# Six of eight key products moved into the norm behind the experts, with mask work, banks of inverse roots and context loads

**Trace summary.** One profiled execution on the slowest core, in us unless ns is written; L12 is line 12 of the kernel. 1 busy time (PEld: TensorE's weight loads), 2 busy tenths in 40 slices (PEclk: granted clock), 3 DMA queues, 4 the chain that ended last, 5 costly groups with the idle time before them and its releaser, 6 DMA issues.

```text
span 2896.0 us, 41803 instructions
## 1 busy us (share of the span) xinstructions
PE 2776.4 (96%) x18525; PEld 1961.6 (68%) x18525; DVE 1175.9 (41%) x1747; ACT 979.7 (34%) x1467; POOL 279.6 (10%) x275
## 2 busy tenths in 40 slices
PE   8999999998999999999999999999999999999898
PEld 3457447446677578888888876788778878864432
DVE  4354354346742443333333334433442442443511
ACT  3243223125443344434434422424422432431310
POOL 1110110113003000000000001111011011000000
PEclk9999999999999999999999999999999999999899
DMA  8963994872022132222222220011001001013198
GB/s 354 376 254 135 364 353 180 345 281 85 0 76 85 48 114 102 100 90 102 98 92 102 96 99 30 23 46 49 27 23 48 27 23 48 27 67 146 42 422 350
DMA packets 61971, 385.60 MB, mean 133 GB/s; under 512 B 6192, under 2 KB 10544, under 8 KB 32352
## 3 DMA queue, kind: packets, MB, share of 16 engines
q1 hardware_dynamic: 27072, 190.58, 17.6%
q0 software_dynamic: 29776, 188.15, 16.9%
q10 hardware_dynamic: 4944, 4.20, 0.4%
HBM read 377.64 MB, written 5.26 MB: 132 GB/s over the span
## 4 chain that ended last, share of the span: by engine, by line
PE 81%; DVE 5%; DMA 3%; ACT 2%; POOL 1%; issue 1%; ACTq 0%; DVEq 0%; POOLq 0%
PE PS L445 11%; PE PS L446 11%; PE PS L447 11%; PE PS L651 3%; PE PS L1941 3%; PE PS L1922 3%; PE PS L1984 3%; PE PS L1942 3%; PE PS L1943 3%; PE PS L1924 3%; PE PS L1923 3%; PE PS L311 3%; PE PS L622 3%; PE PS L1962 2%; PE PS L1300 2%; DMA ring<-in_experts 2%
## 5 line engine op out<-in xcount | busy, mean ns | idle before, releaser
L2162 DVE TENSOR_TENSOR RB<-PS,rows 128x512 f32<-128x512 f32 x104 | 71.9, 691 | 387.9 <-PE PS L1943 387.9
L445 PE MATMUL PS<-H_high,W_high 128*128 128x512 f32 x576 | 224.8, 390 | 2.1 <-DVE rstd L1567 2.1
L445 PE MATMUL PS<-X_high,W_high 128*128 128x512 f32 x576 | 224.5, 390 | 1.3 <-DVE X_low L1259 1.3
L446 PE MATMUL PS<-H_low,W_high 128*128 128x512 f32 x576 | 224.8, 390 | 0.0
L447 PE MATMUL PS<-H_high,W_part 128*128 128x512 f32 x576 | 224.6, 390 | 0.0
L447 PE MATMUL PS<-X_high,W_part 128*128 128x512 f32 x576 | 224.1, 389 | 0.0
L446 PE MATMUL PS<-X_low,W_high 128*128 128x512 f32 x576 | 224.1, 389 | 0.0
L1202 ACT ACTIVATE W_high<-ring 128x2048 fp32r<-128x2048 f32 x72 | 136.9, 1914 | 252.4 <-PE PS L447 252.4
L1206 DVE TENSOR_TENSOR W_part<-ring,W_high 128x2048 fp32r<-128x2048 f32 x63 | 147.0, 2333 | 183.8 <-ACT W_high L1202 183.8
L1245 DVE TENSOR_TENSOR H_low<-T,H_high 128x512 fp32r<-128x512 f32 x144 | 99.4, 690 | 206.2 <-ACT H_high L1232 206.2
L2067 ACT ACTIVATE RC<-PS,vec 128x384 f32<-128x384 f32 (+2 forms) x128 | 76.1, 594 | 288.2 <-PE PS L1924 288.2
(11 more groups left out here) (396 smaller groups left out, 5492.9 us busy)
## 6 DMA issues: line engine op xcount, KB each, us to landing
ring<-in_experts SPq DMA_DIRECT2D x83, 1024.0 KB, 4.8
ring<-in_tiles SPq DMA_DIRECT2D x39, 1024.0 KB, 4.8
RC<-in_ctxN POOLq DMA_DIRECT2D x24, 1536.0 KB, 10.9
RA<-in_ctxT POOLq DMA_DIRECT2D x20, 1536.0 KB, 7.1
T<-in_ctxN POOLq DMA_DIRECT2D x24, 1024.0 KB, 15.3
RA<-in_ctxT POOLq DMA_DIRECT2D x12, 1666.0 KB, 13.6
RB<-in_ctxT POOLq DMA_DIRECT2D x12, 1666.0 KB, 14.6
RB<-in_ctxT POOLq DMA_DIRECT2D x12, 1536.0 KB, 10.4
```

Of the source, the lines that this page charges most:

```text
L445: pe.matmul(ps, a, xh, start=start, stop=False)
L446: pe.matmul(ps, a, xl, start=False, stop=False)
```

**Starting point.**

| | us |
|---|---|
| median of 3 runs | 2900.99 (2897.29 to 2907.21) |
| the profiled execution's own time | 2897.97 |
| its span | 2896.0 |
| TensorE busy | 2776.4 (96%) |
| VectorE / ScalarE / GpSimd busy | 1175.9 / 979.7 / 279.6 |
| chain that ended last: TensorE | 81% |
| mean granted TensorE clock | 0.982 of full speed |

**Task.**

```python
x = x + _L0_xattn_ref(_layernorm(x), ctx_1024, ...)  # stage 1: 3 rounds over the context, GRU
x = x + _L0_attn_ref(_layernorm(x), ...)             # stage 2: state-space scan, feed-forward
x = x + _L0_ffn_ref(_layernorm(x), ...)              # stage 3: conv, attention, 8 experts
x = x + _L1_xattn_ref(_layernorm(x), ctx_1024, ctx_1024, mask, ...)  # stage 4
x = x + _L1_attn_ref(_layernorm(x), ...)             # stage 5: causal attention
x = x + _L1_ffn_ref(_layernorm(x), ...)              # stage 6: routed experts

# end of stage 3
y = einsum(h, w2) + b2; moe_out = einsum(probs, y)
x = layernorm(x + moe_out, ln2_g, ln2_b)
# stage 4
q = (query @ Wq + bq)...; k = (key @ Wk + bk)...; v = (value @ Wv + bv)...
scores = where(mask, q k^T / sqrt(32), neg); w = softmax(scores); out = (w v) @ Wo + bo
```

**Change tried.** Six of stage 4's first eight key products are issued inside stage 3's second norm, in place of its filler matmuls; the high and low parts of the key weights and the context's first half are made earlier. The mask's conversion and reduction move from the start of stage 4 into the last expert. The norms of stages 4 and 5 spread mean and inverse root into banks 2 to 5 instead of 0 to 3. In stage 2 the first norm's inverse root goes to banks 4 to 7, and the other one is spread after the first lag product. In stage 1, rounds 2 and 3, a part of the context is loaded in column halves as each half of the buffer comes free, and one further load waits for an earlier step; two buffers swap places. The diff, cut (the moved `key_columns` and the semaphores' names are left out):

```diff
-        GH = [part("G_high0", "RA", 0), part("G_high1", "RA", 1)]
-        SLH, SLL = part("state_high", "RA", 2), part("state_low", "T1")
+        GH = [part("G_high0", "RA", 0), part("G_high1", "RA", 2)]
+        SLH, SLL = part("state_high", "RA", 1), part("state_low", "T1")
...
-                order += [(n, AT[n]) for n in SMALL if n.startswith(f"s{st}.")]
+                order += [(f"s{st}.{w}", AT[f"s{st}.{w}"]) for w in (("wk", "wq", "wv", "wo") if st == 4 else ("wq", "wk", "wv", "wo"))]
...
-        def norm_pe(pe, at, tag, x, after, n=10):
-
-            norm_mean(pe, at, tag, x, after)
+        def norm_pe(pe, at, tag, x, after, n=10, k0=0, squared=TS[5]):
+
+            norm_mean(pe, at, tag, x, after, k0)
             turn_over(pe, at, 5)
-            norm_squares(pe, at, tag, TS[5])
+            norm_squares(pe, at, tag, squared)
             turn_over(pe, at, 5)
-            norm_scale(pe, at, tag)
+            norm_scale(pe, at, tag, k0)
             turn_over(pe, at, n)
 
...
-        def norm_act(act, at, tag, eps, xc):
+        def norm_act(act, at, tag, eps, xc, squared=TS[5], ahead=None):
 
             act.activation(unread[:, :], C["ident"][:, 0:1], ACT.Sqrt).then_inc(*at.step())
             for c in range(KC):
                 act.wait_ge(*at.done(f"{tag}.centred.{c}"))
-                act.activation(TS[5][:, c, :], xc[:, c, :], ACT.Square).then_inc(*at.step(f"{tag}.square.{c}"))
+                act.activation(squared[:, c, :], xc[:, c, :], ACT.Square).then_inc(*at.step(f"{tag}.square.{c}"))
+            if ahead:
+                ahead()
             norm_root(act, at, tag, eps)
 
...
+                def freed_columns(h):
+                    m0 = HALF[h][0] * P
+                    c0, c1 = SCOLS[h][0]
+                    pool.wait_ge(*at.done(f"{L}.S{h}.0.first"))
+                    for u in (0, 1):
+                        pool.dma_start(CT1[u][h][:, :, c0:c1], t["ctxT"][2 + u, :, :, m0 + c0:m0 + c1])\
+                            .then_inc(*at.load(f"ctxT_loaded{u}{h}", f"{L}.ct{h}.{u}.1"))
+                    c0, c1 = SCOLS[h][1]
+                    pool.wait_ge(*at.done(f"{L}.S{h}.0"))
+                    for u in (0, 1):
+                        pool.dma_start(CT1[u][h][:, :, c0:c1], t["ctxT"][2 + u, :, :, m0 + c0:m0 + c1])\
+                            .then_inc(*at.load(f"ctxT_second{u}{h}", f"{L}.ct{h}.{u}.1.second"))
+
...
+                pool.wait_ge(*at.done(f"{L}.{GRU[4][0]}.used"))
+                transposed(N, 0, 0, 0)
                 pool.wait_ge(*at.done(f"{L}.z.3"))
-                for h in (0, 1):
-                    transposed(N, 0, 0, h)
+                transposed(N, 0, 0, 1)
...
+                        if it and b == 1 and j:
+                            for u in (0, 1):
+                                pe.wait_ge(*at.done(f"{L}.ct{h}.{u}.1.second"))
...
-            norm_scale(pe, at, "s2.ln1")
-            spread_pe(pe, at, "s2.ln.scale", "s2.ln.inverse", RSTD, 4)
-            bank_reader.update({k: "s2.ln.done" for k in range(4, 8)})
+            norm_scale(pe, at, "s2.ln1", 4)
+            turn_over(pe, at, 5, 0)
             for c in CONV_PE:
+                if c == CONV_PE[1]:
+                    pe.wait_ge(*at.done("s2.ln1.done"))
+                    spread_pe(pe, at, "s2.ln.scale", "s2.ln.inverse", RSTD, 4)
+                    bank_reader.update({k: "s2.ln.done" for k in range(4, 8)})
...
-            norm_pe(pe, at, "s3.ln2", X3, chunk_steps("s3.x5."), 22)
+            pe.wait_ge(*at.done("s4.wk.low"))
+            pe.wait_ge(*at.done("s4.0.low0"))
+            key_product(pe, at, 0, 0, 0, 4)
+            key_product(pe, at, 0, 0, 1, 5)
+            norm_mean(pe, at, "s3.ln2", X3, chunk_steps("s3.x5."))
+            key_product(pe, at, 0, 0, 2, 7)
+            norm_squares(pe, at, "s3.ln2", TS[3])
+            key_product(pe, at, 0, 0, 3, 4)
+            norm_scale(pe, at, "s3.ln2")
+            key_product(pe, at, 0, 0, 4, 5)
+            key_product(pe, at, 0, 0, 5, 4)
+            turn_over(pe, at, 6)
 
...
-            norm_act(act, at, "s3.ln2", "eps5", X3)
+            act.wait_ge(*at.done("s4.wk"))
+            act.wait_ge(*at.done(before_wk_high + ".used"))
+            act.activation(W4["wk"][0][:, :, :], wt("s4.wk")[:, :, :], ACT.Copy).then_inc(*at.step("s4.wk.high"))
+            key_out(act, at, 0, 0, 0, 4)
+            key_out(act, at, 0, 0, 1, 5)
+            norm_act(act, at, "s3.ln2", "eps5", X3, TS[3], lambda: key_out(act, at, 0, 0, 2, 7))
+            key_out(act, at, 0, 0, 3, 4)
+            key_out(act, at, 0, 0, 4, 5)
+            key_out(act, at, 0, 0, 5, 4)
 
...
+                if i == E_ - 1:
+                    mask_dve(dve, at)
+                    dve.wait_ge(*at.done("s4.wk.high"))
+                    dve.tensor_tensor(W4["wk"][1][:, :, :], wt("s4.wk")[:, :, :], W4["wk"][0][:, :, :].bitcast(FP32), ALU.subtract).then_inc(*at.step("s4.wk.low"))
...
+        def key_product(pe, at, b, h, n, k):
+            wkh, wkl = W4["wk"]
+            oc = n // 2
+            m = slice(*KCOLS[h][n % 2])
+            w = m.stop - m.start
+            if b == 0 and h == 0:
+                if bank_reader.get(k):
+                    pe.wait_ge(*at.done(bank_reader[k]))
+                bank_reader[k] = f"s4.0.K0.{n}.out"
+            for c in range(KC):
+                high, low = key_columns(wkh, WRAP[0], c, oc, h), key_columns(wkl, WRAP[1], c, oc, h)
+                pe.matmul(bank(k, w), high, CH[h][:, c, m], start=(c == 0), stop=False)
+                pe.matmul(bank(k, w), high, CL[h][:, c, m], start=False, stop=False)
+                mm = pe.matmul(bank(k, w), low, CH[h][:, c, m], start=False, stop=(c == KC - 1))
+            mm.then_inc(*at.step(f"s4.{b}.K{h}.{n}"))
+
+        def key_out(act, at, b, h, n, k):
+            m0, (c0, c1) = HALF[h][0], KCOLS[h][n % 2]
+            act.wait_ge(*at.done(f"s4.{b}.K{h}.{n}"))
+            act.activation(KT[:, n // 2, m0 * P + c0:m0 * P + c1], bank(k, c1 - c0),
+                           ACT.Identity, bias=v("bk4s" if h else "bk4", n // 2)).then_inc(*at.step(f"s4.{b}.K{h}.{n}.out"))
+
...
+                else:
+                    pool.wait_ge(*at.done("s3.moe5.y3.out"))
                 pool.dma_start(CT[0][:, :, :], t["ctxT"][b, :, :, 0:mt * P]).then_inc(*at.load("ctxT_loaded00", f"{N}.ct0"))
                 pool.wait_ge(*at.done(f"{N}.ct0"))
                 if b == 0:
-                    pool.wait_ge(*at.done("s4.ln.done"))
+                    pool.wait_ge(*at.done("s3.moe7.h3.3"))
...
-            norm_pe(pe, at, "s4.ln", X, chunk_steps("x3.") if 3 in stages else ["x"])
+            norm_pe(pe, at, "s4.ln", X, chunk_steps("x3.") if 3 in stages else ["x"], 7, 2, TS[3])
...
-            keys(0, 0)
+            key_product(pe, at, 0, 0, 6, 0)
+            key_product(pe, at, 0, 0, 7, 1)
...
-            norm_act(act, at, "s4.ln", "eps5", TS[0])
-            act.wait_ge(*at.done("s4.wk"))
-            if before_wk_high:
-                act.wait_ge(*at.done(before_wk_high + ".used"))
-            act.activation(W4["wk"][0][:, :, :], wt("s4.wk")[:, :, :], ACT.Copy).then_inc(*at.step("s4.wk.high"))
+            norm_act(act, at, "s4.ln", "eps5", TS[0], TS[3])
...
-            keys_out(0, 0)
+            for k in (0, 1):
+                key_out(act, at, 0, 0, 6 + k, k)
+            for c in range(KC):
+                context_high(0, c)
...
-        def s4_dve(dve, at):
+        def mask_dve(dve, at):
 
             dve.wait_ge(*at.done("mask"))
-            if 1 in stages:
-                dve.wait_ge(*at.done("x1"))
             dve.tensor_scalar(keep, PR[:, 0, :].bitcast(I32), 0, None, ALU.not_equal).then_inc(*at.step())
             dve.wait_ge(*at.own())
             dve.tensor_scalar(maskneg[:, :], keep, -NEG, NEG, ALU.mult, ALU.add).then_inc(*at.step())
             dve.tensor_reduce(flag, keep, AX.X, ALU.max).then_inc(*at.step("s4.flag"))
             dve.tensor_tensor(FOLD, C["ident"][:, 0:S], C["ident"][:, S:P], ALU.add).then_inc(*at.step("s4.fold"))
-            norm_dve(dve, at, "s4.ln", X, N4, xc=N4)
-            for w in ("wk", "wv"):
-                dve.wait_ge(*at.done(f"s4.{w}.high"))
-                dve.tensor_tensor(W4[w][1][:, :, :], wt(f"s4.{w}")[:, :, :], W4[w][0][:, :, :].bitcast(FP32), ALU.subtract).then_inc(*at.step(f"s4.{w}.low"))
+
+        def s4_dve(dve, at):
+
+            norm_dve(dve, at, "s4.ln", X, N4, xc=N4, k0=2)
             dve.wait_ge(*at.own())
             for to, of in zip(WRAP, W4["wk"]):
                 dve.tensor_copy(to[:, :, 0:S], of[:, :, D - S:D].bitcast(FP32)).then_inc(*at.step())
                 dve.tensor_copy(to[:, :, S:P], of[:, :, 0:S].bitcast(FP32)).then_inc(*at.step("s4.wrapped"))
+            dve.wait_ge(*at.done("s4.wv.high"))
+            dve.tensor_tensor(W4["wv"][1][:, :, :], wt("s4.wv")[:, :, :], W4["wv"][0][:, :, :].bitcast(FP32), ALU.subtract).then_inc(*at.step("s4.wv.low"))
```

(48 more changed lines are left out.)

**After the run.** Run time went down by 1.0%.

| | before | after |
|---|---|---|
| first measurement, median | 2902.59 us (2897.29 to 2907.21) | 2868.51 us (2867.21 to 2874.44) |
| ratio, 95% interval | | 0.9898 (0.988 to 0.9916) |
| second measurement, median | 2898.25 us | 2865.8 us |
| ratio, 95% interval | | 0.9889 (0.9867 to 0.9911) |
| span of the first profiled execution | 2896.0 us | 2872.6 us |

The kernel is 30 to 34 us faster, where 19 were forecast. The two profiled executions of the same new kernel lie 8.3 us apart, so a single difference of spans (23.4 us or 31.7 us) says less than the ratio. One execution of the kernel before (4659 us) and one of stage 2's part alone (5606 us) were slow: the ratios leave them out, the medians printed still hold them.

What follows compares the result with a forecast made beforehand. TensorE was taken to bound the kernel where the change acts. The terms 12.5 - 1.2 + 3.3 + 2 - 1 + 3 + 0.4 gave 19 us, from 2901 to 2882 us, range 2874 to 2891.

Steps and rivals of the forecast that it cites:

- Six key products, mask work and banks around the two norms: Around the decoder's first norm: products leaving the dense stretch save 12.5 us, mask work leaving the path 3.3.
- the queries' start: Two norms: first query product begins chunk by chunk instead of after four multiplies, about 1 us each, 2 us.
- the norm's steps: Norm behind the experts: products 0 and 1 hold the mean 0.7 us, product 3 the root's spread 0.5; -1.2 us.
- the values' weights: Behind the decoder's first norm: the values' low weights come late, a loss of about 1 us.
- Slack in the last expert: Last expert: about 6.1 us of mask and key-weight work fits VectorE's 8.21 us idle before the outputs.
- Stage 1, forecast 3 us: Stage 1: context by halves shortens the one wait of 4.9 us for a load, by 3 us.
- Stage 2, forecast 0.4 us: Stage 2, the lag convolutions' norm: the change gives about 0.4 us.
- The strongest way to a slower kernel: Norm behind the experts: late operands of early products delay everything over 20 us, to 2905 us; chance of slower 0.02.
- The banks of both norms: Two norms: inverse root in banks 2 to 5 lets queries begin earlier, about 1 us in each.

Runs made afterwards that it cites:

- stage 2's part alone: Kernel before plus only stage 2's changes: first inverse root in banks 4 to 7, other spread later, five fillers in the wait; 2894.01 us, ratio 0.9987.
- Keys and mask alone: Kernel before plus only the moved key products, their operands and the moved mask work; 2882.74 us, ratio 0.9951.
- the mask alone: Kernel before with only the mask work moved into the last expert; 2896.98 us, ratio 1.0002.
- the banks alone: Kernel before with only mean and inverse root of stages 4 and 5 in banks 2 to 5, 7 fillers instead of 10; 2893.96 us, ratio 0.9988.
- Stage 1's part alone: Kernel before plus only stage 1's changes: context loaded in column halves, a load waiting for an earlier step, swapped buffers; 2886.99 us, ratio 0.9964.
- the halves alone: Kernel before with only stage 1's context loads in column halves, without the early load and swapped buffers; ratio 0.9981.

**Why the prediction was wrong: two terms in other stages were too small.**

The kernel ran 30 to 34 us faster, 1.0 to 1.1%, where 19 us were forecast. The main cause of the gain is what was forecast: work and waits around stage 4's first norm, 14.0 us in both profiles of the new kernel. What was missed lies in stages 1 and 2, which together gave some 14 us instead of 3.4 (10.4 and 3.8 by the times of each part alone). Figures "in the trace" say how much earlier the same VectorE instructions began than in the profile of the kernel before.

- **Six key products, mask work and banks around the two norms, forecast 14.6 us** (12.5 for the products, 3.3 for the mask, 1 for the queries' start, less 1.2 for the norm's steps and 1 for the values' weights). Right: 14.0 us between the last expert and the first value in two executions. Keys and mask alone gave 12.8 us there and 14.2 us by the times (ratio 0.9951), the mask alone 3.2 us, the banks alone 1.3 us. TensorE waits 0.7 us for the values' low weights, near the 1 us forecast.
- **Slack in the last expert.** The forecast let the mask work and the key weights' low part, about 6.1 us, fit into the 8.21 us in which VectorE sat idle before the last expert's first output. They did not fit: that output began 4.9 us later against the last expert's start. The weights' low part ahead of them, which had taken 2.29 us, took 8.91, since it stood behind GpSimd's subtraction of 7.15 us, and TensorE waited 1.5 us for it. It cost little, because the outputs then followed each other faster: at VectorE's additions behind them 1.8 us were left. With GpSimd started later the low part took 2.29 us again and 0.6 us of the stretch came back. The forecast asked whether GpSimd would be done in time and not whom it would hold up.
- **Stage 1, forecast 3 us, got about 8 (5 to 10).** This is the first step that failed. The prediction took "the one wait of 4.9 us for a load". There were two: round 3 had its own of 5.0 us. The list of waits put it down to VectorE, but TensorE went on at 533.65 us, 0.24 us behind the landing of the load (0.25 us in round 2), and loading the context in column halves removed both. Stage 1's part alone made the kernel 10.4 us faster (ratio 0.9964, 0.9953 to 0.9976), and the halves alone brought the end of stage 1 forward by 8.1 us in the trace and the kernel's time by 5.5 us (ratio 0.9981, 0.9968 to 0.9995). In the traces of five kernels with this part stage 1 came out 5.1 to 10.0 us shorter, and in four of five without it 0.5 to 2.9 us longer, so the size is rough. The waits didn't vanish whole: TensorE now waits 2.2 us in each of the two rounds for the next load of the context, and still 7.5 us in two places for the values' loads (7.9 before). Behind the wait the score products had run at a granted clock of 0.56; that half clock went too. Filler in place of the wait, which kept the clock at 1.00, gave 2.1 us in the trace over the two rounds but nothing the times resolve, so the clock's share stays open.
- **Stage 2, forecast 0.4 us, got 5.6.** This is the second step that failed, and the plainest. The forecast gives 0.4 us without a row; it stood for the one spread taken off the chain. But the first lag product writes a PSUM bank that also held the spread inverse root, and so waited until all four chunks had read it: 4.74 us, in the list of waits. With the root in banks 4 to 7 the wait was 0.20 us; 3.6 us came by the earlier start, 2.0 us more because the products behind it no longer ran at half clock (granted 0.69, then 1.00). The trace shows 5.5 or 5.6 us in each of five profiles with this part. That the bank did it, and not the later spread or the five fillers that came with it, is read from the wait and not tested by a run. By the times that part alone gave 3.8 us (ratio 0.9987, 0.9974 to 1.0), and its profile lost 4.2 us again in stage 3's attention to a clock of 0.62. The same loss stood in one of four other profiles with this part and in none of those without it, too few to say that it belongs to it.
- **The strongest way to a slower kernel**, early products standing ahead of the mean with operands not ready: it did not happen. Those products even served: with the mean's sums put first, TensorE idled 2.39 us, the clock fell to 0.67 over the next products, and the first value came 3.3 us later against the last expert. By the times that kernel reached a ratio of 0.9913 where the new kernel has 0.9889 and 0.9898, with intervals that overlap.
- **The banks of both norms, forecast 1 us each**: right. With the banks alone the trace shows 1.3 us in stage 4's norm and 1.25 us in stage 5's, and the latter in every profile of a kernel with them. By the times they gave 3.5 us (0.3 to 7); what goes beyond 2.6 is within what varies.

By the times the parts add up: 10.4 + 3.8 + 14.2 + 3.5 = 31.9 us, against 32.2 for the whole (0.9889 of 2898.25). The four intervals together leave some 8 us either way (an estimate from their widths), so that they meet so closely is luck. The forecast failed in two terms: stage 1's, taken from one row of the list of waits where two belonged to it, and stage 2's, taken from no row.

**What to carry to other kernels.**

Take every row of the list of waits that the diff touches, look at the same place in each later round, and ask which buffer or bank is held, not only which engine is named: both missed terms stood in that list at 4 to 5 us each. An engine's name beside a wait is checked against the landing of the loads it also waits for. When a wait for a load goes, the next load is looked at: here 2.2 us in each round came back. When a wait goes, count the half clock behind it where real products follow it (2.0 of 5.6 us here), and little where only filler does (1.2 us). Before VectorE work is moved into idle time, look at what GpSimd runs there, and at whether the outputs behind it can catch up.

**What the runs showed of the hardware.**

- VectorE's tensor_tensor between SBUF tiles stood until GpSimd's operation ended: 8.91 us instead of 2.29, and 5.04 us instead of 0.22 for 64 columns. A tensor_scalar of 1664 columns beside GpSimd's cast took 3.46 us instead of 1.03. A tensor_reduce inside GpSimd's subtraction kept its 1.88 us.
- Two executions of the same kernel differed by 8.3 us in span, 4.3 of it in one stretch at a granted clock of 0.62 against 1.00. Stage 4's dense part, the same in all kernels, took between 4.2 us less and 5.8 us more than in the trace before. So a gain of a few us is read from the stretch where the change acts, and the ratio decides for the whole.
